# Scaling the class rows of an edge-routing stage: the low-part rows on ScalarE, the high-part rows alone on GpSimd

## The chip, the cores and the metric

The kernel runs on one core of one Trainium2 chip. The metric is the device time of one execution in microseconds (us). Three timed executions of the kernel before gave 576.59, 577.11 and 577.88 us, so the median is 577.11 us. Each core has a matrix engine (TensorE, PE in the profile), a vector engine (VectorE, DVE), ScalarE (ACT), GpSimd (POOL) and a queue engine (SyncE, SP). They run their own instruction lists in order and wait for each other by semaphores.

## What is computed

64 images become 65 tokens each of 64 features (a wavelet transform, a resize and a linear map, with a class token ahead). Then an attention-like block of four state-space layers, then a graph block with 4 experts over 262,144 edges. Cut to what matters here:

```python
h = tok_ref(x, W, b)                       # wavelet, resize, linear: [64, 64, 64]
h = concat([cls_tok, h], axis=1)           # [64, 65, 64], 4160 nodes
h = h + attn_ref(layernorm(h))             # four layers: y = gelu(...) + h; layernorm(y)
h = h + ffn_ref(layernorm(h), edge_index)
...
def ffn_ref(x, edge_index, ...):           # a graph attention gives each node its expert weights
    ...                                    # leaky_relu(a_src[src] + a_dst[dst]), softmax over the edges of dst
    agg = segment_sum(msg, dst)            # then a layer norm, the best 2 of 4 experts, softmax
    for ei in range(4):
        out += gate[ei] * (gelu(x @ W1[ei] + b1[ei]) @ W2[ei] + b2[ei])
```

Only edges whose source and destination are real nodes count one by one, and those have to be brought to the partition that holds their destination: partition p holds 33 nodes, its class. That is the routing that the change touches.

## The kernel before, in words

The program is written by hand, one instruction list for each engine; nothing is scheduled by a tool, so the order of the code is the order on the engine.

**Keys.** VectorE packs each edge into a key and takes the largest keys of each partition, 160 columns (`RCOLS`). For each column `c` it writes a one-hot row of 128 classes (L1170): `first_row(c)` is that row, a [128, 128] float16 view in `spread_room` whose elements lie 4 apart. TensorE counts the classes (L759) and its last matmul (L771) raises `cnt_ev`.

**Routing.** The 160 columns go in 10 groups of 16 (`RBLK`). For each column, TensorE multiplies a one-hot row scaled by the key with the column's rank steps, 128x193 values of sign (`rank_steps`), and adds into PSUM. The key is split into a high and a low part (`khi`, `klo`, by `key_parts` on GpSimd), so there are two scaled rows and two matmuls a column (L797 with the high row, L799 with the low row). Four pieces feed a group:

- GpSimd, `scale_rows`: 16 instructions write the low rows into `lo_rows` (L941; a ring of 6 groups in `late`), a drain, then 16 scale the one-hot rows by `khi` in place (L944), a drain that raises `scaled_ok`. From group 6 on it waits until the group that used the ring slot was routed (`v_used`).
- VectorE, `ranks_block`: 32 instructions of L1236 for two groups, then `rloc` (L1240), which raises `rank_ok` for each group.
- ScalarE, `rank_steps_act`: waits for `rank_ok`, then 16 Sign activations (L616) write the group's rank steps into one of two buffers. The last raises `pos_ok`.
- TensorE, `route_pe`: waits for `scaled_ok` and `pos_ok`, then 32 matmuls. The table `ROUTED_AT` puts group 0 behind the first layer's matmuls, two groups behind each of the next three, and groups 7, 8 and 9 behind the last linear map.

**The layers, beside the routing.** In each of four layers (`r` = 1 to 4) VectorE ends a layer norm by writing `u` (L906, five pieces); TensorE transposes it (L723); ScalarE copies the transposes out of PSUM (`evacuate_T`, L660); TensorE does the mixing and linear matmuls; VectorE meanwhile makes the ranks of two groups, then adds the mix into `xc` (L2068 to L2070); ScalarE takes the Gelu of it (L1850, two halves, with a table load ahead); VectorE adds that to `u` (L2074) and goes into the next layer norm (L893, L896), for which ScalarE takes the squares (L714) and the root (L716). ScalarE's list for such a layer is:

```python
evacuate_T(act, r)
rank_steps_act(act, 2 * r - 2, 0, RBLK)   # r = 1 to 5: 16 Signs, behind the wait for rank_ok
...                                       # r <= 4: Gelu, two halves
rank_steps_act(act, 2 * r - 1, 0, 10)     # 10 Signs
root(act, r + 1)                          # two squares, the root
rank_steps_act(act, 2 * r - 1, 10, RBLK)  # 6 Signs
```

At `r` = 5 both groups' 32 Signs stand together, ahead of the last squares. After it VectorE writes `u` once more, TensorE transposes it and makes the node table (L2006), SyncE stores it, and GpSimd gathers 164 columns of it by indirect DMA (L921), which with the ends (L1004) and the last sums fills the rest of the time.

Of the kernel before, what the change touches and what calls it, by code (L numbers as in the profile page):

```python
# [15 lines left out]
F16 = mybir.dt.float16  # L16
# [3 lines left out]
ALU = mybir.AluOpType  # L20
ACT = mybir.ActivationFunctionType
X = mybir.AxisListType.X

P = 128
# [6 lines left out]
HEADS, EXPERTS, HE = 4, 4, 16  # L31
# [41 lines left out]
RBLK = 16  # L73
LO_RING = 6
# [41 lines left out]
def tower(nc, x, cls_tok, tok_W, tok_b, Win, bin_, Wout, bout, A, Bm, Cm, Dm, W_gat, att_src, att_dst,  # L116
          b_gat, ln_gamma, ln_beta, W1, b1, W2, b2, edge_index, c_step, c_eye, c_before, c_pick, c_wave,
          c_waver, out):
    with ExitStack() as ctx:
        def sb(name, shape, dt=F32):  # L120
            return ctx.enter_context(nc.sbuf_tensor(name, shape, dt))
# [4 lines left out]
        def sem(name):  # L126
            return ctx.enter_context(nc.semaphore(name))
# [47 lines left out]
        spread_room = sb("spread_room", [P, ROOM])  # L175
# [43 lines left out]
        oh = sb("oh", [P, 2, BLK, P], F16)  # L219
# [37 lines left out]
        prep_free = EXPERTS * SLOTS * H - RBLK * STEP_W // 2  # L257
        rank_steps = [spread_room[:, prep_free:EXPERTS * SLOTS * H], key[:, 0:RBLK * STEP_W // 2]]
        rank_steps = [a.bitcast(F16).rearrange("p (j x) -> p j x", x=STEP_W) for a in rank_steps]
        lo_rows = late[:, 0:6 * RBLK * P // 2].bitcast(F16).rearrange("p (q j c) -> p q j c", q=LO_RING, j=RBLK)  # L260
        rloc, khi, klo = (key[:, 1600 + i * RCOLS:1600 + (i + 1) * RCOLS] for i in range(3))
        base_keep, start64 = key[:, ECOL + P:ECOL + 2 * P], key[:, ECOL + 2 * P:ECOL + 3 * P]
# [79 lines left out]
        prep_ev = sem("prep_evacuated")  # L342
# [20 lines left out]
        eye_ok = sem("half_identity_ready")  # L363
        nafter_ok = sem("not_behind_ready")
        scaled_ok = sem("class_rows_scaled")
        pos_ok = sem("rank_steps_spread")
        v_used = sem("keys_routed")
        more_ok = sem("more_columns_ready")
# [27 lines left out]
        hsum_st = sem("last_count_stored")  # L396
# [4 lines left out]
        nt_st = sem("node_rows_stored")  # L401
# [25 lines left out]
        pads_st = sem("pad_rows_stored")  # L427
# [35 lines left out]
        PREP_STEPS = 14  # L463
# [143 lines left out]
        def rank_steps_act(act, g, lo, hi):  # L607


            if lo == 0:  # L610
                act.wait_ge(rank_ok, g + 1)
                if g >= 2:
                    act.wait_ge(v_used, g - 1)
            for j in range(lo, hi):
                c = g * RBLK + j
                m = act.activation(rank_steps[g % 2][:, j, 0:CW + 1], halves[:, :], ACT.Sign, bias=rloc[:, c:c + 1],  # L616
                                   scale=-1.0)
            if hi == RBLK:
                m.then_inc(pos_ok, 1)
# [128 lines left out]
        def first_row(j):  # L748
            return ohs[:, j // HRUN, :, j % HRUN]
# [44 lines left out]
        def route_group(pe, hi_row, lo_rows_, steps):  # L794

            for j in range(RBLK):
                pe.matmul(bank6[:, 0:CW + 1], hi_row(j), steps[:, j, 0:CW + 1], start=False, stop=False,  # L797
                          skip_group_check=True)
                m = pe.matmul(bank6[:, 256:256 + CW + 1], lo_rows_[:, j, :], steps[:, j, 0:CW + 1], start=False, stop=False,  # L799
                              skip_group_check=True)  # L800
            m.then_inc(v_used, 1)

        def route_pe(pe, g):

            pe.wait_ge(scaled_ok, g + 1)
            pe.wait_ge(pos_ok, g + 1)
            route_group(pe, lambda j: first_row(g * RBLK + j), lo_rows[:, g % LO_RING], rank_steps[g % 2])

        def route_more_pe(pe):

# [113 lines left out]
        def key_parts(pool, at, n):  # L924

            hi, lo = khi[:, 0:n], klo[:, 0:n]
            pool.tensor_scalar(hi, at, -255.5, 1.0 / 512, ALU.add, ALU.mult)  # L927
            pool.drain()
            pool.tensor_scalar(hi, hi, MAGIC, -MAGIC, ALU.add, ALU.add)
            pool.drain()  # L930
            pool.tensor_scalar(lo, hi, -512.0, 0.0, ALU.mult, ALU.add)
            pool.drain()
            pool.tensor_tensor(lo, lo, at, ALU.add)
            pool.drain()
            pool.tensor_scalar(lo, lo, 0.5, 0.0, ALU.mult, ALU.add)
            pool.drain()

        def scale_rows(pool, hi_row, lo_rows_, c):

            for j in range(RBLK):  # L940
                pool.tensor_scalar(lo_rows_[:, j, :], hi_row(j), klo[:, c + j:c + j + 1], 0.0, ALU.mult, ALU.add)  # L941
            pool.drain()  # L942
            for j in range(RBLK):
                pool.tensor_scalar(hi_row(j), hi_row(j), khi[:, c + j:c + j + 1], 0.0, ALU.mult, ALU.add)  # L944
            pool.drain().then_inc(scaled_ok, 1)  # L945

        def first_rows_pool(pool, g):

            if g == 0:
                pool.wait_ge(cnt_ev, 1)  # L950
                key_parts(pool, lkey_tab[:, 0:RCOLS], RCOLS)
            if g >= LO_RING:
                pool.wait_ge(v_used, g - LO_RING + 1)
            scale_rows(pool, lambda j: first_row(g * RBLK + j), lo_rows[:, g % LO_RING], g * RBLK)

        def route_more_pool(pool):

            nbig = nc.gpsimd.value_load(ctl[0:1, 2:3], min_val=1, max_val=ECOL // BIG)
            with pool.If(nbig > R_BIG):
                with pool.Fori(R_BIG, nbig) as i:  # L960
                    await_then_pass(pool, more_ok, i - (R_BIG - 1), pool_passed)
                    key_parts(pool, rloc[:, BIG:2 * BIG], BIG)
                    for q in range(BIG // RBLK):
                        scale_rows(pool, lambda j: oh[:, q, j, :], lo_rows[:, q], q * RBLK)

        def chunk_pool(pool, t, first=False):

# [39 lines left out]
        def await_then_pass(eng, s, value, passed):  # L1007

            eng.wait_ge(s, value)
            eng.sem_inc(passed, 1)  # L1010
# [807 lines left out]
        def _(act):  # L1818
# [21 lines left out]
            for r in range(LAYERS + 2):  # L1840
                evacuate_T(act, r)
                if r >= 1:
                    rank_steps_act(act, 2 * r - 2, 0, RBLK)
                if r == LAYERS + 1:
                    rank_steps_act(act, 2 * r - 1, 0, RBLK)
                    route_more_act(act)
                if 1 <= r <= LAYERS:
                    for k, a in enumerate(HALVES):
                        act.wait_ge(y_ok, 2 * r - 1 + k)
                        act.activation(sq[:, a, :], xc[:, a, :], ACT.Gelu).then_inc(g_ok, 1)  # L1850
                    rank_steps_act(act, 2 * r - 1, 0, 10)
                    root(act, r + 1)
                    rank_steps_act(act, 2 * r - 1, 10, RBLK)
                if r == LAYERS:
                    root(act, r + 2)
# [42 lines left out]
        def _(pool):  # L1898
# [25 lines left out]
            for g in range(RCOLS // RBLK):  # L1924
                first_rows_pool(pool, g)
            route_more_pool(pool)

            pool.wait_ge(nt_st, 16 * 4)
# [24 lines left out]
        def _(pe):  # L1953
# [25 lines left out]
            for r in range(LAYERS + 2):  # L1979
                transposes(pe, r)  # L1980
                if r == 0:
                    places_pe(pe)
                for k in range(5):
                    pe.wait_ge(t_ev, 5 * r + k + 1)
                    if 1 <= r <= LAYERS:
                        for i in range(4 * k, min(4 * k + 4, PAIRS)):
                            m = mix(pe, r - 1, i)
                        if k == 4:
                            m.then_inc(mix_ok, 1)
                    if k >= 1:  # L1990
                        for i in range(4 * k - 4, 4 * k):
                            linear(pe, r, i)
                linear(pe, r, PAIRS - 1).then_inc(y_mm, 1)
                if r == 0:
                    clear_chunk_pe(pe)
                for g in ROUTED_AT[r]:
                    route_pe(pe, g)
                if r == LAYERS + 1:
                    route_more_pe(pe)
# [183 lines left out]
```

## Time and profile before

| | |
|---|---|
| median of the timed executions | 577.11 us (576.59 to 577.88) |
| the profiled execution, its own time | 574.89 us |
| its span, first to last instruction | 573.0 us |
| busy in the span: PE, DVE, ACT, POOL | 320.1, 477.4, 245.6, 371.0 us |
| mean granted TensorE clock | 0.68 of full speed |

The profiled execution took 1.9 us more than its span, and 2.2 us less than the median. The share of busy time is a mean over stages: until 109 us the keys are made, from 109 to 282 us the layers run beside the routing, from 286 us on GpSimd issues gathers. What a change in one stage is worth is read in that stage, from which wait ends last there. Line numbers (L941) are those of the kernel before.

### The profile page before, as it was taken

How to read it: one execution, taken by the hardware profiler on the slowest of the kernel's cores; microseconds unless marked ns; L12 is line 12 of the kernel's file. 1: busy time of each engine (PE TensorE's matmuls, PEld its weight loads, DVE VectorE, ACT ScalarE, POOL GpSimd, SP SyncE). 2: the span in 40 equal slices, each digit the busy share in tenths (PEclk: the TensorE clock that was granted, in tenths of full speed). 3: DMA queues.
4: the chain of work that ended last, by engine and by line, in shares of the span. 5: the costliest groups of instructions: out<-in, count | busy, mean ns of one | idle time of the engine just before them, and what ended most of it. 6: DMA issues, size and time to landing. Idle time of an engine off the chain costs nothing.

```text
span 573.0 us, 7940 instructions
## 1 busy us (share of the span) xinstructions
PE 320.1 (56%) x2164; PEld 258.9 (45%) x2164; DVE 477.4 (83%) x1579; ACT 245.6 (43%) x604; POOL 371.0 (65%) x549
## 2 busy tenths in 40 slices
PE   0596778785475665084899998897879100000000
PEld 0591668785465665074656565665757100000000
DVE  3997879869999999999779999999995699244886
ACT  0122220418685868555322228977892200000432
POOL 4060000499999999996077777777767778777710
PEclk9999657889596969577655555756786555555555
DMA  9600000030000000003153222222121583112011
GB/s 259 132 16 1 2 1 1 2 148 1 1 1 2 1 1 1 1 1 77 48 124 53 41 40 40 31 34 35 21 39 28 150 192 115 9 10 64 11 42 37
DMA packets 39242, 25.93 MB, mean 45 GB/s; under 512 B 33226, under 2 KB 37275, under 8 KB 37911
## 3 DMA queue, kind: packets, MB, share of 16 engines
q1 hardware_dynamic: 31143, 22.69, 14.8%
q0 software_dynamic: 6304, 2.43, 5.2%
q10 hardware_dynamic: 1744, 0.25, 0.3%
q8 instruction: 18, 0.29, 0.2%
q14 instruction: 33, 0.27, 0.2%
HBM read 13.99 MB, written 11.35 MB: 44 GB/s over the span
## 4 chain that ended last, share of the span: by engine, by line
POOL 58%; issue 24%; POOLq 6%; SPq 5%; DVE 3%; PE 2%; DMA 1%; DVEq 1%; ACT 0%
POOL late L921 29%; POOL spread_room L944 12%; POOL late L941 11%; POOL key L1004 5%; POOLq L945 2%; SPq L1728 2%; SPq L1736 2%; POOLq L1069 1%; POOLq L942 1%; PE wide L2006 1%; DVE spread_room L1358 1%; DMA b2r<-in_b 1%; SPq L1730 1%; DMA key<-scan_tab,endi 0%; PE bank L797 0%
## 5 line engine op out<-in xcount | busy, mean ns | idle before, releaser
L921 POOL DMA_INDIRECT late<-node_tab,srci x164 | 166.8, 1017 | 70.9 <-issue 70.9
L944 POOL TENSOR_SCALAR spread_room<-spread_room,key 128x128 f16<-128x128 f16 x160 | 82.3, 674 | 1.6 <-issue 1.6
L651 PEld LDWEIGHTS wide<-w,oh 128*128 128x128 f32 x264 | 52.7, 296 | 46.2 <-issue 33.8
L941 POOL TENSOR_SCALAR late<-spread_room,key 128x128 f16<-128x128 f16 x160 | 70.2, 464 | 2.3 <-issue 2.3
L557 ACT ACTIVATE spread_room<-wlin,iota 128x160 bf16<-128x160 bf16 x198 | 64.6, 421 | 0.4 <-DVEq L1481 0.4
L651 PE MATMUL wide<-w,oh 128*128 128x64 f32 x264 | 59.0, 395 | 5.2 <-ACT oh L690 5.2
L642 PE MATMUL wide<-uT,w 64*128 64x512 f32 (+1 forms) x72 | 58.6, 938 | 0.0
L723 PE MATMUL wide<-eye,u 128*128 128x128 f32 x112 | 22.7, 382 | 56.6 <-DVE u L906 56.2
L723 PEld LDWEIGHTS wide<-eye,u 128*128 128x128 f32 x112 | 19.5, 201 | 58.8 <-DVE u L906 57.6
L927 POOL TENSOR_SCALAR key<-tabs 128x160 f32<-128x160 f32 x1 | 0.3, 325 | 67.0 <-PE bank L771 67.0
L1236 DVE SCALAR_TENSOR_TENSOR oh<-iota,late,bank 128x128 f16<-128x128 f32 x160 | 43.7, 339 | 0.0
L690 ACT ACTIVATE oh<-wide,b1c 128x512 f32<-128x512 f32 (+1 forms) x36 | 23.2, 648 | 40.8 <-PE wide L642 40.8
L1591 DVE COPY_PREDICATED late<-tabs,bank 128x768 f32<-128x768 uint16 x33 | 33.7, 1021 | 2.5
L616 ACT ACTIVATE spread_room<-halves,key 128x193 f16<-128x193 f16 x80 | 28.3, 445 | 16.2 <-DVE key L1240 16.2
L1960 PE MATMUL wide<-waver,spread_room 96*96 96x32 f32 x128 | 20.7, 347 | 21.1 <-DMA pick<-c_pick 21.1
L517 DVE TENSOR_SCALAR spread_room<-bank 128x192 bf16<-128x192 bf16 x192 | 31.9, 245 | 0.2
L714 ACT ACTIVATE sq<-xc 128x1024 f32<-128x1024 f32 (+1 forms) x14 | 15.2, 1084 | 35.8 <-DVE xc L896 35.0
L1960 PEld LDWEIGHTS wide<-waver,spread_room 96*96 96x96 f32 x128 | 20.6, 280 | 21.1 <-DMA pick<-c_pick 21.1
L616 ACT ACTIVATE key<-halves,key 128x193 f16<-128x193 f16 x80 | 28.6, 443 | 0.0
L739 PE MATMUL wide<-wlin,uT 128*128 128x128 f32 x192 | 28.1, 300 | 0.0
L679 ACT ACTIVATE late<-late 128x512 f32<-128x512 f32 (+1 forms) x2 | 1.0, 522 | 62.7 <-DVEq L1611 62.7
L739 PEld LDWEIGHTS wide<-wlin,uT 128*128 128x128 f32 x192 | 25.6, 212 | 0.3
(358 smaller groups left out, 886.5 us busy)
## 6 DMA issues: line engine op xcount, KB each, us to landing
spread_room<-ye_tab SPq DMA_DIRECT2D x4, 1056.0 KB, 10.9
ye_tab<-oh SPq DMA_DIRECT2D x64, 64.0 KB
late<-node_tab,srci POOLq DMA_INDIRECT x164, 4.0
spread_room<-in_x SPq DMA_DIRECT2D x4, 576.0 KB, 10.5
late<-in_edge_index SPq DMA_DIRECT2D x2, 1024.0 KB, 6.4
tab_save<-tabs SPq DMA_DIRECT2D x1, 2048.0 KB, 6.3
scan_tab<-late SPq DMA_DIRECT2D x1, 1536.0 KB, 5.9
h<-h_tab SPq DMA_DIRECT2D x1, 1056.0 KB, 8.0
```

What stands on the lines that cost most here:

```text
L557: m = act.activation(hl[:, d], codes, ACT.Sign, bias=iota[:, d:d + 1], scale=-1.0)
L616: m = act.activation(rank_steps[g % 2][:, j, 0:CW + 1], halves[:, :], ACT.Sign, bias=rloc[:, c:c + 1], scale=-1.0)
L642: pe.matmul(wide[:, (k % 2) * 512:(k % 2) * 512 + n], w1[lo:lo + 64, e, :], rhs, start=True, stop=True).then_inc(hid_mm, 1)
L651: last = pe.matmul(wide[:, (2 + b) * 512 + H * r4:(2 + b) * 512 + H * r4 + H], hidT[:, b, P * r4:P * r4 + P], w2[:, e, :], start=True, sto ...
L723: last = (pe.transpose(wide[:, 128 * i:128 * i + 128], u[:, 2 * i:2 * i + 2, :], eye[:, :]) if i < 16 else pe.transpose(wide[0:64, 2048:20 ...
L739: return pe.matmul(wide[:, 128 * i:128 * i + 128], uT[:, i, :], wlin[:, w, :], start=True, stop=True)
L921: pool.indirect_dma_start(gath[:, l, :], None, node_tab, bass.IndirectOffsetOnAxis(ap=srci[:, l:l + 1], axis=0)).then_inc(signal, 16)
L941: pool.tensor_scalar(lo_rows_[:, j, :], hi_row(j), klo[:, c + j:c + j + 1], 0.0, ALU.mult, ALU.add)
L944: pool.tensor_scalar(hi_row(j), hi_row(j), khi[:, c + j:c + j + 1], 0.0, ALU.mult, ALU.add)
L1236: v.scalar_tensor_tensor(unused[:, j, :], iota[:, 0:P], cls[:, j:j + 1], base[:, :] if offsets is None else offsets, ALU.is_equal, ALU.mul ...
L1591: v.copy_predicated(adst[:, :, :], mid(place_m[:, s, :].bitcast(U16), HEADS), bc(node_dst[:, s, :], CW))
L1960: last = pe.matmul(wide[0:SIDE, (i % 4) * 512 + 32 * k:(i % 4) * 512 + 32 * k + 32], xs[:, 4 * i + k, :], waver[:, :], start=True, stop=True)
```

## The change

ScalarE now writes the low rows, one Copy with the scale `klo` ahead of each Sign. GpSimd writes only the high rows, into a new ring of six groups, `hi_rows`, that is contiguous and lies in the front of `spread_room`; the one-hot rows are no longer changed. TensorE reads `hi_rows`. GpSimd waits, ahead of the key parts, for the work that had used the front of `spread_room`; a new semaphore tells ScalarE that the key parts are there. The path for more than 160 columns (`route_more_pool`) computes as before.

```diff
+        hi_rows = spread_room[:, 0:LO_RING * RBLK * P // 2].bitcast(F16).rearrange("p (q j c) -> p q j c", q=LO_RING, j=RBLK)
...
+        parts_ok = sem("key_parts_ready")
...
                 act.wait_ge(rank_ok, g + 1)
                 if g >= 2:
                     act.wait_ge(v_used, g - 1)
+                act.wait_ge(parts_ok, 1)
             for j in range(lo, hi):
                 c = g * RBLK + j
+                act.activation(lo_rows[:, g % LO_RING, j, :], first_row(c), ACT.Copy, scale=klo[:, c:c + 1])
                 m = act.activation(rank_steps[g % 2][:, j, 0:CW + 1], halves[:, :], ACT.Sign, bias=rloc[:, c:c + 1],
                                    scale=-1.0)
...
-            route_group(pe, lambda j: first_row(g * RBLK + j), lo_rows[:, g % LO_RING], rank_steps[g % 2])
+            route_group(pe, lambda j: hi_rows[:, g % LO_RING, j, :], lo_rows[:, g % LO_RING], rank_steps[g % 2])
...
         def first_rows_pool(pool, g):
 
             if g == 0:
                 pool.wait_ge(cnt_ev, 1)
+                pool.wait_ge(prep_ev, PREP_STEPS)
+                pool.wait_ge(nt_st, 16)
+                pool.wait_ge(hsum_st, 16)
+                pool.wait_ge(pads_st, 16 * (EXPERTS + 1))
                 key_parts(pool, lkey_tab[:, 0:RCOLS], RCOLS)
+            if g == 0:
+                pool.sem_inc(parts_ok, 1)
             if g >= LO_RING:
                 pool.wait_ge(v_used, g - LO_RING + 1)
-            scale_rows(pool, lambda j: first_row(g * RBLK + j), lo_rows[:, g % LO_RING], g * RBLK)
+            for j in range(RBLK):
+                c = g * RBLK + j
+                pool.tensor_scalar(hi_rows[:, g % LO_RING, j, :], first_row(c), khi[:, c:c + 1], 0.0, ALU.mult, ALU.add)
+            pool.drain().then_inc(scaled_ok, 1)
```

ScalarE's list in a layer, from the last Signs of the first group over the Gelu (L1850) into the second group. Before (`late` holds the low rows, `halves` and `key` are the Sign's input and bias, `xc` the Gelu's input):

```order
L616 ACTIVATE spread_room<-halves,key 128x193 [waits keys_routed,ranks_ready]
L616 ACTIVATE spread_room<-halves,key 128x193 x15
L1850 ACT_TABLE_LOAD
L1850 ACTIVATE sq<-xc 128x1024 [waits mixed_summed]
L1850 ACTIVATE sq<-xc 128x1088 [waits mixed_summed]
L616 ACTIVATE key<-halves,key 128x193 [waits keys_routed,ranks_ready]
L616 ACTIVATE key<-halves,key 128x193 x9
```

And now, from the last pair of the first group on (L619 is the Copy, L620 the Sign, L1863 the Gelu):

```order
L619 ACTIVATE late<-spread_room,key 128x128
L620 ACTIVATE spread_room<-halves,key 128x193
L1863 ACT_TABLE_LOAD
L1863 ACTIVATE sq<-xc 128x1024 [waits mixed_summed]
L1863 ACTIVATE sq<-xc 128x1088 [waits mixed_summed]
L619 ACTIVATE late<-spread_room,key 128x128 [waits key_parts_ready,keys_routed,ranks_ready]
L620 ACTIVATE key<-halves,key 128x193
```

What moved: 16 Copies stand among the 16 Signs ahead of the Gelu's table load, 10 among the Signs behind it, and the first Copy of a group stands behind the wait for the ranks.

GpSimd's list from the key parts on. Before:

```order
L927 TENSOR_SCALAR key<-tabs 128x160 [waits counts_read]
L929 TENSOR_SCALAR key<-key 128x160
L931 TENSOR_SCALAR key<-key 128x160
L933 TENSOR_TENSOR key<-key,tabs 128x160
L935 TENSOR_SCALAR key<-key 128x160
L941 TENSOR_SCALAR late<-spread_room,key 128x128 x16
L944 TENSOR_SCALAR spread_room<-spread_room,key 128x128 x16
```

And now:

```order
L931 TENSOR_SCALAR key<-tabs 128x160 [waits last_count_stored,node_rows_stored,pad_rows_stored,prep_evacuated,counts_read]
L933 TENSOR_SCALAR key<-key 128x160
L935 TENSOR_SCALAR key<-key 128x160
L937 TENSOR_TENSOR key<-key,tabs 128x160
L939 TENSOR_SCALAR key<-key 128x160
L966 TENSOR_SCALAR spread_room<-spread_room,key 128x128 x96
L966 TENSOR_SCALAR spread_room<-spread_room,key 128x128 [waits keys_routed]
L966 TENSOR_SCALAR spread_room<-spread_room,key 128x128 x15
```

What moved: of 32 instructions a group, 16 are left, and the first six groups (96 instructions) still run without a wait for the routing.

## Rows read from the trace of the kernel before

**Rows 1.** The page's chain of waits that ended last: shares by engine, by line.

```profile
POOL 58%; issue 24%; POOLq 6%; SPq 5%; DVE 3%; PE 2%; DMA 1%; DVEq 1%; ACT 0%
POOL late L921 29%; POOL spread_room L944 12%; POOL late L941 11%; POOL key L1004 5%; POOLq L945 2%; SPq L1728 2%; SPq L1736 2%; POOLq L1069 1%; POOLq L942 1%; PE wide L2006 1%; DVE spread_room L1358 1%; DMA b2r<-in_b 1%; SPq L1730 1%; DMA key<-scan_tab,endi 0%; PE bank L797 0%
```

**Rows 2.** Waits from 105 to 285 us: waiter, releaser, us in total, times, longest.

```profile
ACT sq L714 <- DVE xc L896: 35.0, 9, 19.3
ACT uT L660 <- PE wide L723: 21.8, 22, 9.4
ACT spread_room L616 <- DVE key L1240: 16.2, 5, 3.7
PE bank L797 <- POOLq L945: 7.3, 1, 7.3
```

**Rows 3.** One stretch: busy us and instructions of PE, PEld, DVE, ACT, POOL; clock.

```profile
200.00:220.00 20.00, 14.02 (x114) 13.57 (x115) 18.91 (x85) 14.97 (x32) 19.44 (x43) 0.77 0.00 0
```

**Rows 4.** Timeline of PE behind the last group: start, us, line, [idle before <-releaser].

```profile
267.74 0.35 PE L797 MATMUL bank<-key,spread_room 128*128 128x193 f16 x1 [7.29 <-POOLq L945]
...
273.69 0.27 PE L725 MATMUL wide<-eye,u 128*64 128x128 f32 x1
274.83 4.58 PE L2006 MATMUL wide<-wg,uT 128*128 128x48 f32 x32 [0.87 <-ACT uT L664]
```

**Rows 5.** Timeline of DVE: the layer norm's output in layer 2 and the last.

```profile
177.29 3.03 DVE L906 TENSOR_TENSOR u<-xc,s 128x512 f32<-128x512 f32 x5
...
270.24 2.63 DVE L906 TENSOR_TENSOR u<-xc,s 128x512 f32<-128x512 f32 x5
```

**Rows 6.** Timeline of ACT in layer 2.

```profile
158.34 5.66 ACT L616 ACTIVATE spread_room<-halves,key 128x193 f16<-128x193 f16 x16 [3.14 <-DVE key L1240]
164.01 1.28 ACT L1850 ACT_TABLE_LOAD   x1
165.31 2.18 ACT L1850 ACTIVATE sq<-xc 128x1024 f32<-128x1024 f32 x2
167.39 3.56 ACT L616 ACTIVATE key<-halves,key 128x193 f16<-128x193 f16 x10
```

**Rows 7.** DVE in the same layer: the sum that needs the Gelu.

```profile
166.42 2.57 DVE L2074 TENSOR_TENSOR u<-u,sq 128x1024 f32<-128x1024 f32 x2
```

**Rows 8.** Groups by line and shape on ACT: busy, mean ns, idle before, releaser.

```profile
L1850 ACT ACTIVATE sq<-xc 128x1024 f32<-128x1024 f32 x4 | 4.2, 1062 | 0.5 <-DVE xc L2068 0.4
L616 ACT ACTIVATE spread_room<-halves,key 128x193 f16<-128x193 f16 x80 | 28.3, 445 | 16.2 <-DVE key L1240 16.2
L557 ACT ACTIVATE spread_room<-wlin,iota 128x160 bf16<-128x160 bf16 x198 | 64.6, 421 | 0.4 <-DVEq L1481 0.4
```

**Rows 9.** Timeline of ACT near the end: 17 Copies with a per-partition scale.

```profile
541.65 4.17 ACT L1371 ACTIVATE spread_room<-spread_room,u 128x64 f32<-128x64 f32 x17 [2.39 <-DVEq L1718]
```

**Rows 10.** Timeline of ACT: squares of layers 1 and 4 (first and last of four).

```profile
145.50 2.31 ACT L714 ACTIVATE sq<-xc 128x1024 f32<-128x1024 f32 x2 [1.92 <-DVE xc L896]
...
227.90 2.31 ACT L714 ACTIVATE sq<-xc 128x1024 f32<-128x1024 f32 x2 [1.93 <-DVE xc L896]
```

**Rows 11.** Timeline of ACT behind the last layer: second group of Signs, last squares.

```profile
257.36 5.64 ACT L616 ACTIVATE key<-halves,key 128x193 f16<-128x193 f16 x16
265.74 2.31 ACT L714 ACTIVATE sq<-xc 128x1024 f32<-128x1024 f32 x2 [2.74 <-DVE xc L896]
```

**Rows 12.** GpSimd: both groups by line, then one block of 16 in the timeline.

```profile
L944 POOL TENSOR_SCALAR spread_room<-spread_room,key 128x128 f16<-128x128 f16 x160 | 82.3, 674 | 1.6 <-issue 1.6
L941 POOL TENSOR_SCALAR late<-spread_room,key 128x128 f16<-128x128 f16 x160 | 70.2, 464 | 2.3 <-issue 2.3
...
155.45 5.65 POOL L941 TENSOR_SCALAR late<-spread_room,key 128x128 f16<-128x128 f16 x16 [0.20 <-issue]
```

**Rows 13.** Timeline of PE: transposes at the head of layer 2 and of the last.

```profile
150.73 3.68 PE L723 MATMUL wide<-eye,u 128*128 128x128 f32 x16 [11.72 <-DVE u L906]
...
244.46 3.67 PE L723 MATMUL wide<-eye,u 128*128 128x128 f32 x16 [21.32 <-DVE u L906]
```

More of the change, by code:

```diff
@@ L936, in key_parts, with scale_rows @@
             pool.drain()
-        def scale_rows(pool, hi_row, lo_rows_, c):
+        def scale_rows(pool, row, lo_rows_, hi_row, c):
             for j in range(RBLK):
-                pool.tensor_scalar(lo_rows_[:, j, :], hi_row(j), klo[:, c + j:c + j + 1], 0.0, ALU.mult, ALU.add)
+                pool.tensor_scalar(lo_rows_[:, j, :], row(j), klo[:, c + j:c + j + 1], 0.0, ALU.mult, ALU.add)
             pool.drain()
             for j in range(RBLK):
-                pool.tensor_scalar(hi_row(j), hi_row(j), khi[:, c + j:c + j + 1], 0.0, ALU.mult, ALU.add)
+                pool.tensor_scalar(hi_row(j), row(j), khi[:, c + j:c + j + 1], 0.0, ALU.mult, ALU.add)
             pool.drain().then_inc(scaled_ok, 1)
@@ L963, in route_more_pool @@
                     for q in range(BIG // RBLK):
-                        scale_rows(pool, lambda j: oh[:, q, j, :], lo_rows[:, q], q * RBLK)
+                        scale_rows(pool, lambda j: oh[:, q, j, :], lo_rows[:, q], lambda j: oh[:, q, j, :], q * RBLK)
         def chunk_pool(pool, t, first=False):
```

## The prediction

> **What bounds the kernel now.** Start with the chain of waits. It gives GpSimd 58% of the span, of which the two row-scaling lines L944 and L941 make 23% [rows 1]. Read alone, that says: halve GpSimd's scaling and some 60 us go. Do not stop there: a chain follows one path, and says nothing of how late the next path is.
>
> So read the waits of the stretch in which the scaling runs, 105 to 285 us. In all of it TensorE waits for GpSimd's scaling once, for 7.3 us, ahead of the last group [rows 2]. Everyone else waits for VectorE: ScalarE stands 35.0 us until `xc` is centred and 16.2 us until the ranks are there. The 21.8 us for TensorE's transposes come from `u`, again VectorE's. Then read a stretch of the windows: from 200 to 220 us VectorE is busy 18.91 of 20 us, GpSimd 19.44, ScalarE 14.97 [rows 3]. VectorE is the bound of the layers; GpSimd is full, but it works ahead, and only its last group is late.
>
> How late? The last group starts on TensorE at 267.74, and the transposes that need VectorE's last `u` end at 273.69 + 0.27 = 273.96 [rows 4]. VectorE ends that `u` at 270.24 + 2.63 = 272.87 [rows 5]. With GpSimd out of the way the transposes still end after 272.87. So all that the 7.3 us wait is worth is below 273.96 - 272.87 = 1.09 us; I take half, **0.5 us**.
>
> Last, read ScalarE's order in a layer, because that is where work is added. In layer 2 it ends the 16 Signs at 164.0, loads the Gelu's table at 164.01 with no idle time between, starts the Gelu at 165.31 and is through its first half about 1.06 later, at 166.4 [rows 6, 8]. VectorE starts the sum that needs it at 166.42 [rows 7]. ScalarE and VectorE thus meet here without slack. Ahead of the first Gelu halves of all four layers together ScalarE idles 0.5 us [rows 8].
>
> **What the change adds, on ScalarE.** 160 Copies of 128x128 float16 with a per-partition scale. The trace has no such shape; the price is the pitch of instructions that follow each other, not the duration of one, since they overlap. 80 Signs of 193 columns take 28.3 us, 0.353 each [rows 8]. 17 Copies with a per-partition scale of 64 columns take 4.17 us, 0.245 each [rows 9]. Between them lies (0.353 - 0.245) / 129 = 0.84 ns a column, so 128 columns come to 0.245 + 64 x 0.84 ns = **0.299 us**. The 160-column activations agree: 64.6 / 198 = 0.326 [rows 8], the line gives 0.325; they write runs of four elements apart, which costs nothing to be seen. The strided read of the one-hot rows is not in the trace for ScalarE. Bounds: 0.245 (as 64 columns) and 0.353 (as 193).
>
> The Trainium skill budgets more (ScalarE: Activation LUTs, section Rules for kernel authors): about 0.3 us an ACTIVATE and 0.83 ns an element, 0.41 us here as an estimate from that page. By it the sum below would end some 15 us higher. The rows do not agree for instructions in a row: 193 columns take 0.353 there, not 0.46.
>
> Now which of the Copies lie on the path. In a layer, 16 stand ahead of the Gelu and behind the wait for the ranks, so they can't use the idle time ahead of that wait (3.14 us in layer 2 [rows 6]). 10 stand between the Gelu and the squares. 6 stand behind the root; there TensorE's transposes and mixing, not ScalarE's evacuation, set the pace, and VectorE makes ranks meanwhile, so I cost them at nothing. If that cover were gone they would add 6 x 0.299 = 1.8 us a layer. Behind the last layer all 32 stand ahead of the last squares.
>
> - Gelu: 4 x 16 x 0.299 = 19.1, less 0.5 of idle time [rows 8] = 18.6 us.
> - Squares: 4 x 10 x 0.299 = 12.0. ScalarE idles 1.92 ahead of the squares of layer 1 and 1.93 in layer 4 [rows 10]; taken with the two between (somewhat less), 7.4 us. Left: 4.6 us. Both engines start here from the same Gelu, so this slack still stands when the Gelu is late.
> - Last squares: 32 x 0.299 = 9.6, less 2.74 of idle time [rows 11] = 6.9 us.
>
> Together 136 x 0.299 - 10.6 = **30.1 us** later.
>
> **What it removes, on GpSimd.** 160 of 320 instructions. A block of 16 strided reads with contiguous writes takes 5.65 us undisturbed [rows 12], the form of all 10 blocks now; the mean with disturbance is 70.2 / 10 = 7.0. Six groups run without a wait, in some 42 us; the other four each wait for the group six before to be routed, which happens at the latest in layer 3, while groups 7 to 9 are wanted only behind layer 4. So GpSimd leaves the path: -0.5 us, as above. The added waits ahead of the key parts cost nothing: on TensorE the matmuls that raise `cnt_ev` stand behind its own wait for the last prepared weights, and the stores of zeros are among the first of SyncE's list. And the one-hot rows aren't overwritten, so no reader has to be waited for.
>
> GpSimd and VectorE disturb each other: `u` takes 3.03 us with GpSimd busy and 2.63 at the end [rows 5]. With GpSimd idle more, four such passes lie on the path behind its work (layers 2 to 4 and the second norm behind layer 4): 4 x 0.4 = **-1.6 us**, between 0 and 3.
>
> The Trainium skill has the mechanism (SBUF — State Buffer, section SBUF: two separate sides): VectorE and GpSimd lock a shared port pair for a whole instruction, and ScalarE has its own ports. What `u` gains agrees with it; it makes the Copies free of contention, not short.
>
> **TensorE** issues the same matmuls, from contiguous rows. It idles longer ahead of the transposes, but these start slow already: 3.68 us behind 11.72 us of idle time, 3.67 behind 21.32 [rows 13]. More idle time costs nothing there.
>
> **The sum.** 30.1 - 0.5 - 1.6 = 28.0 us. The profiled execution took 574.89 us, 2.2 less than the median of 577.11; it becomes 602.9, and the median **605**. All behind `u`, the gathers too, shifts by the same amount. With 0.245 a Copy: 33.3 - 10.6 - 2.1 = 20.6, or 597.7. With 0.353: 48.0 - 12.7 = 35.3, or 612.4.
>
> **Rivals.**
>
> 1. *The Copies hide, and the kernel gets faster.* ScalarE's idle time of 35.0 + 21.8 + 16.2 = 73 us [rows 2] is more than 160 x 0.299 = 47.8. If the layers had 4.8 us of slack ahead of each Gelu, only -0.5 - 1.6 would be left: 575.0. That amount of slack is the point that decides; the rows show 0.5 for four layers. The idle time lies behind waits that the Copies stand behind too. 5%.
> 2. *Two functions in turn don't overlap.* Then each pays its duration, not its pitch: a Sign 0.445 [rows 8], 0.092 more, and a Copy 0.299 + 0.092. 136 x 0.483 - 12.7 = 53.0 us: 630. Against it: the Signs behind a Gelu start at 167.39, before the Gelu ends at 165.31 + 2.18 = 167.49 [rows 6]. 6%.
> 3. *GpSimd stays late, and nothing moves*: the wait for `keys_routed` would have to hold its last group. It waits for group 3, routed in layer 3, two layers before group 9 is wanted. A change of about 0: 577. 2%.
>
> **How the numbers follow.** The forecast has 87%. Its bounds give 597.7 to 612.4; with the 0 to 3 us of VectorE's relief and a microsecond of scatter, 596 to 614, which leaves out rivals 1 to 3 and a little of the forecast's ends. A measurement of this kernel can tell about 0.2% (1.2 us) from no change. Faster 5%, the same 2%, slower 93%.
>
> **What would show it.** Right, if in the new profile: Copy and Sign together take about 0.65 us in a row; the Gelu's table load follows the 16th Sign at once in every layer; VectorE waits some 4 us for ScalarE ahead of L2074 in each layer and about 1 us at L900; the last squares follow the 32nd Sign without idle time; GpSimd's last block ends in layer 4 at the latest; the time from one layer's squares to the next grows from (227.90 - 145.50) / 3 = 27.5 us [rows 10] to some 33. Wrong, if the pair's pitch is far from 0.65, if VectorE has no wait for the Gelu, or if GpSimd ends last again.

## The result, and the profile of the changed kernel

The changed kernel takes 601.18 us (median of 4, 600.5 to 602.59) where the kernel before takes 576.85 us (median of 4 on the same chip): a ratio of 1.0424, 95% interval 1.0378 to 1.0470. (The ratios leave out an execution more than 1.5% above its kernel's fastest, as one of experiment 3 and two of experiment 8 are; medians and counts have them in.) It is **slower by 24 us**, on the side and by the mechanism that was forecast; the forecast time of 605.0 us is 4 us too high. The profiled execution took 600.94 us, with a span of 599.1 us against 573.0, so 26.1 us are to be found between the two traces.

First the waits of the changed kernel from 105 to 315 us that bear on the change (waiter, releaser, us in total, times, longest). In this kernel L619 is the Copy, L620 the Sign, L718 the squares, L1863 the Gelu; VectorE's L904 and L2087 read the squares and the Gelu:

```profile
POOL spread_room L966 <- PE bank L803: 30.6, 2, 18.4
PE bank L801 <- ACT spread_room L620: 21.3, 5, 7.6
DVE u L2087 <- ACT sq L1863: 16.9, 4, 5.0
ACT late L619 <- DVE key L1253: 14.9, 5, 4.3
DVE s L904 <- ACT sq L718: 10.3, 5, 7.1
DVE u L2069 <- PE wide L744: 3.2, 1, 3.2
```

The third and the fifth line are the loss. Before, VectorE, which bounds the layers, stood idle ahead of these two lines for 0.5 and 0.2 us in all, the last number of each row (125 to 272 us):

```profile
L900 DVE TENSOR_REDUCE s<-sq 128x16 f32<-128x1024 f32 (+1 forms) x12 | 15.0, 1251 | 0.2
L2074 DVE TENSOR_TENSOR u<-u,sq 128x1024 f32<-128x1024 f32 (+1 forms) x8 | 10.3, 1325 | 0.5
```

Now it stands 16.9 + 10.3 = 27.2 us for ScalarE. In the waits of the changed kernel, the second line shows TensorE's new wait for the Signs, a consequence; the wait for GpSimd's last group [rows 2] is gone. GpSimd now waits for TensorE instead (30.6 us) and loses nothing by it.

ScalarE's timeline in layer 1 shows why (start, us, line, [idle before <-releaser]):

```profile
132.61 0.41 ACT L619 ACTIVATE late<-spread_room,key 128x128 f16<-128x128 f16 x1 [4.32 <-DVE key L1253]
...
142.28 0.40 ACT L619 ACTIVATE late<-spread_room,key 128x128 f16<-128x128 f16 x1
...
143.05 1.28 ACT L1863 ACT_TABLE_LOAD   x1
144.34 2.06 ACT L1863 ACTIVATE sq<-xc 128x1024 f32<-128x1024 f32 x2
```

Sixteen Copies and Signs in turn take 143.05 - 132.61 = 10.44 us, 0.6525 a pair. With 0.353 for the Sign [rows 8] a Copy costs **0.2995 us**, though its own row says 0.40: they overlap. (Layers 2 to 4 take 10.47 or 10.48 us for the sixteen pairs.) The table load follows at once, where the Signs alone took 5.66 us [rows 6]. VectorE's row in this layer; before, it had no wait at this place [rows 7, of layer 2]:

```profile
145.43 2.92 DVE L2087 TENSOR_TENSOR u<-u,sq 128x1024 f32<-128x1024 f32 x2 [4.13 <-ACT sq L1863]
```

The other three layers show 2.98, 4.97 and 4.85 us. In layer 2, with 2.98, VectorE had also stood 1.34 + 0.79 us for TensorE, so all four together were held up by 16.9 + 2.1 = 19.0 us, which is 4 x 16 x 0.2995 = 19.2.

Behind the last layer the 32 pairs stand ahead of the last squares (ScalarE, then VectorE):

```profile
293.60 0.39 ACT L619 ACTIVATE late<-spread_room,key 128x128 f16<-128x128 f16 x1
...
294.24 2.04 ACT L718 ACTIVATE sq<-xc 128x1024 f32<-128x1024 f32 x2
```

```profile
295.31 2.42 DVE L904 TENSOR_REDUCE s<-sq 128x16 f32<-128x1024 f32 x2 [7.06 <-ACT sq L718]
...
298.59 2.63 DVE L910 TENSOR_TENSOR u<-xc,s 128x512 f32<-128x512 f32 x5
```

The squares had 2.74 us of slack [rows 11] and have none. GpSimd's last block shows that it is through in layer 3, waiting for a place in the ring:

```profile
205.18 5.62 POOL L966 TENSOR_SCALAR spread_room<-spread_room,key 128x128 f16<-128x128 f16 x16 [12.24 <-PE bank L803]
```

The 26.1 us, as the shift of one row after another (the change's start less that of before):

| what has passed | shift, us | gained or lost there |
|---|---|---|
| `u` ahead of layer 1 (L2069; 122.66 before) | +1.65 | +1.65 |
| squares of layer 4 (250.52; 227.90 before [rows 10]) | +22.62 | +21.0 |
| squares of the second norm (261.28; 239.05 before) | +22.23 | -0.4 |
| last squares (294.24; 265.74 before [rows 11]) | +28.50 | +6.3 |
| end of the span | +26.1 | -2.4 |

From layer 1's squares (152.78) to layer 4's a layer takes 97.74 / 3 = 32.6 us. The +1.65 has no Copy in it, as the first starts at 132.61 us. It is TensorE's: half arises in small matmuls whose results VectorE copies (waits of 1.71, 0.34 and 1.35 us, before 1.30, none and 0.84), half in its 32 linear matmuls, for which VectorE waits 3.19 us (before 2.37) and which took 5.37 us before. TensorE in the changed kernel:

```profile
117.84 6.07 PE L743 MATMUL wide<-wlin,uT 128*128 128x128 f32 x32
```

The granted clock was 0.50 from 116 to 120 us and 0.66 from 120 to 124 (0.64 and 0.93 before). At the end it was the other way round: the node table's matmuls took 3.77 us against 4.58 [rows 4]. I come back to this clock below.

### The profile page after: what moved, and what is told of

Same layout as the page of the kernel before. It is cut to its first block, busy times and chain, and to the rows that moved or that the text cites. A ratio compares the mean times of both kernels' runs of the same rounds, so it can differ in the third digit from the quotient of the medians.

```text
span 599.1 us, 7934 instructions
## 1 busy us (share of the span) xinstructions
PE 327.1 (55%) x2164; PEld 264.9 (44%) x2164; DVE 474.9 (79%) x1579; ACT 290.5 (48%) x764; POOL 285.1 (48%) x389
## 4 chain that ended last, share of the span: by engine, by line
POOL 32%; DVE 21%; ACT 16%; issue 13%; PE 9%; DVEq 5%; DMA 2%; POOLq 1%; SPq 0%; ACTq 0%
POOL late L925 27%; ACT late L619 5%; POOL key L1017 5%; ACT key L620 3%; ACT spread_room L620 3%; PE wide L743 2%; DVE oh L1249 2%; DVE key L1092 2%; PE wide L727 2%; DVE tabs L1145 2%; DVEq L1148 2%; DVE spread_room L1183 2%; PE bank L735 2%; DVE key L1088 1%; DVE u L910 1%
## 5 line engine op out<-in xcount | busy, mean ns | idle before, releaser
L966 POOL TENSOR_SCALAR spread_room<-spread_room,key 128x128 f16<-128x128 f16 x160 | 67.4, 451 | 32.2 <-PE bank L803 30.6
L619 ACT ACTIVATE late<-spread_room,key 128x128 f16<-128x128 f16 x160 | 63.5, 397 | 14.9 <-DVE key L1253 14.9
L655 PEld LDWEIGHTS wide<-w,oh 128*128 128x128 f32 x264 | 49.9, 281 | 45.8 <-issue 32.6
L655 PE MATMUL wide<-w,oh 128*128 128x64 f32 x264 | 56.0, 379 | 6.7 <-ACT oh L694 6.7
L646 PE MATMUL wide<-uT,w 64*128 64x512 f32 (+1 forms) x72 | 56.0, 901 | 0.0
L620 ACT ACTIVATE key<-halves,key 128x193 f16<-128x193 f16 x80 | 35.7, 447 | 0.0
L620 ACT ACTIVATE spread_room<-halves,key 128x193 f16<-128x193 f16 x80 | 35.7, 446 | 0.0
L801 PE MATMUL bank<-spread_room 128*128 128x193 f16 x80 | 20.5, 313 | 21.3 <-ACT spread_room L620 21.3
L743 PEld LDWEIGHTS wide<-wlin,uT 128*128 128x128 f32 x192 | 26.1, 215 | 0.3
```

Source lines behind the costliest of these rows:

```text
L619: act.activation(lo_rows[:, g % LO_RING, j, :], first_row(c), ACT.Copy, scale=klo[:, c:c + 1])
L646: pe.matmul(wide[:, (k % 2) * 512:(k % 2) * 512 + n], w1[lo:lo + 64, e, :], rhs, start=True, stop=True).then_inc(hid_mm, 1)
L655: last = pe.matmul(wide[:, (2 + b) * 512 + H * r4:(2 + b) * 512 + H * r4 + H], hidT[:, b, P * r4:P * r4 + P], w2[:, e, :], start=True, sto ...
L743: return pe.matmul(wide[:, 128 * i:128 * i + 128], uT[:, i, :], wlin[:, w, :], start=True, stop=True)
L966: pool.tensor_scalar(hi_rows[:, g % LO_RING, j, :], first_row(c), khi[:, c:c + 1], 0.0, ALU.mult, ALU.add)
```

## The experiments

Each is an edit of the changed kernel, except where another base is named. Medians and ratios are against the kernel before on the same chip (575.5 us for the first four, 576.5 for the others).

**1. No Copies, GpSimd's relief alone.**

```diff
-                act.activation(lo_rows[:, g % LO_RING, j, :], first_row(c), ACT.Copy, scale=klo[:, c:c + 1])
...
-            route_group(pe, lambda j: hi_rows[:, g % LO_RING, j, :], lo_rows[:, g % LO_RING], rank_steps[g % 2])
+            route_group(pe, lambda j: hi_rows[:, g % LO_RING, j, :], zero_rows, rank_steps[g % 2])
```

> The changed kernel without ScalarE's Copies: nobody writes the low rows, and TensorE multiplies a tile of zeros in their place (the low part of the keys is left out, so sources are wrong; instructions elsewhere are as many). Theory (ScalarE's Copies make all of the loss, and GpSimd's halved work is worth no more than its late last group and a little relief of VectorE): 576.9 - 0.5 - 1.6, some 575, within 573 to 577. Rival A (the loss comes from the new ring, its waits or TensorE's reads): some 601. Rival B (GpSimd's 23% of the chain of waits is worth its length): below 560.

Measured: 576.35 us (10 runs), ratio 1.0001 (0.9970 to 1.0032). Without the Copies the loss is gone. But the relief of GpSimd, which I had put at some 2 us, does not show in the time either; the interval leaves it 1.7 us at most. TensorE's timeline behind the last group, then VectorE's copy of the node table:

```profile
264.61 0.23 PE L822 MATMUL bank<-zero_h,eye_h 128*128 128x128 f16 x1
269.28 3.68 PE L727 MATMUL wide<-eye,u 128*128 128x128 f32 x16 [4.45 <-DVE u L910]
272.75 0.42 PE L729 MATMUL wide<-eye,u 128*64 128x128 f32 x1
273.80 7.06 PE L2019 MATMUL wide<-wg,uT 128*128 128x48 f32 x32 [0.63 <-ACT uT L668]
```

```profile
281.45 0.66 DVE L2106 COPY sq<-wide 128x480 f32<-128x480 f32 x1 [4.75 <-PE wide L2021]
```

VectorE's last `u` starts at 268.54, 1.7 us earlier than before [rows 5]: that is the relief. But the routing is done at 264.8 us and TensorE stands idle for 4.45 us. Then the transposes take 3.68 us (1.92 before, where the routing ran right up to them) and the node table's matmuls 7.06 (4.58 before [rows 4]). That gives the gain back.

**2. The Copies undone, GpSimd writes both rings.**

```diff
-                act.activation(lo_rows[:, g % LO_RING, j, :], first_row(c), ACT.Copy, scale=klo[:, c:c + 1])
...
             for j in range(RBLK):
                 c = g * RBLK + j
+                pool.tensor_scalar(lo_rows[:, g % LO_RING, j, :], first_row(c), klo[:, c:c + 1], 0.0, ALU.mult, ALU.add)
+            for j in range(RBLK):
+                c = g * RBLK + j
                 pool.tensor_scalar(hi_rows[:, g % LO_RING, j, :], first_row(c), khi[:, c:c + 1], 0.0, ALU.mult, ALU.add)
```

> The contiguous ring alone: GpSimd writes the low and the high rows, both into rings; ScalarE writes none. Theory: 20 blocks of 16, 5.65 to 7.0 us each, from 111 us on, end between 224 and 252 us, ahead of the 260 at which TensorE wants the last group; gain 0.5 us or so, no change to be measured: 574 to 577.5. Rival (the ring and the added waits cost time): near 601.

Measured: 580.77 us, ratio 1.0106 (1.0072 to 1.0139): a miss, slower by 5 to 6 us. GpSimd's last block ends at 254.0 us and no group is late, so the ring does what it should. The rows show +1.3 us ahead of layer 1 (TensorE's linear matmuls 5.72 us), +1.74 us in layer 4, where VectorE waits 0.96 and 0.78 us for TensorE (its mixing took 3.52 us, before 1.90), and `u` at 3.00 to 3.17 us, with GpSimd scaling beside it, in the last three norms of the layers (2.84 to 2.94 before). Together that is some 3.6 us. Of the 5.2 us between the two spans, 3.9 stand ahead of the last `u`, and 1.3 behind it. None of it was tried by itself; what causes it stays open.

**3. The same 160 Copies, moved ahead of the wait for the ranks.** The even groups' 16 Copies stand ahead of `rank_ok`, in ScalarE's idle time; the odd groups' stay among the Signs.

```diff
+                act.wait_ge(parts_ok, 1)
+                if g % 2 == 0:
+                    if g >= LO_RING:
+                        act.wait_ge(v_used, g - LO_RING + 1)
+                    for j in range(RBLK):
+                        c = g * RBLK + j
+                        act.activation(lo_rows[:, g % LO_RING, j, :], first_row(c), ACT.Copy, scale=klo[:, c:c + 1])
                 act.wait_ge(rank_ok, g + 1)
...
-                act.activation(lo_rows[:, g % LO_RING, j, :], first_row(c), ACT.Copy, scale=klo[:, c:c + 1])
+                if g % 2:
+                    act.activation(lo_rows[:, g % LO_RING, j, :], first_row(c), ACT.Copy, scale=klo[:, c:c + 1])
```

> The changed kernel with the 16 Copies of each even group ahead of the wait for the ranks, where ScalarE idles (4.3 us in layer 1, some 2.6 in layers 2 to 4, 2.9 behind the last). Theory (what counts is whether a Copy stands behind that wait): the 16.9 us that VectorE waits for the Gelu fall to some 7, the 7.1 us ahead of the last squares to some 4: 601.2 - 12.7, some 588.5, within 586 to 592. Rival (the number of Copies counts, not their place): 601.

Measured: 588.26 us, ratio 1.0247 (1.0214 to 1.0280). The same number of instructions, and the loss against the kernel before is 12.8 us by the medians in place of 24.3. The waits of this kernel (its trace is of the shortest of four executions, 582.6 us):

```profile
DVE s L911 <- ACT sq L725: 7.8, 5, 4.4
DVE u L2094 <- ACT sq L1870: 5.2, 4, 2.5
```

The wait for the Gelu falls from 16.9 to 5.2 us, that for the squares from 10.3 to 7.8: what counts is where a Copy stands, not that it is there.

**4. 96 Copies, all in idle time.** Groups 0 and 1 ahead of layer 1; then the even group's 8 ahead of the ranks' wait, 5 ahead of the squares and 3 behind the root. GpSimd does the low rows of groups 3, 5, 7 and 9.

```diff
...
+                if r == 0:
+                    act.wait_ge(parts_ok, 1)
+                    low_rows_act(act, 0, 0, RBLK)
+                    low_rows_act(act, 1, 0, RBLK)
+                if 1 <= r <= LAYERS:
+                    low_rows_act(act, 2 * r, 0, 8)
...
+                    low_rows_act(act, 2 * r, 8, 13)
...
+                    low_rows_act(act, 2 * r, 13, RBLK)
...
```

> ScalarE writes the low rows of groups 0, 1, 2, 4, 6, 8 (96 Copies), all where it idles: 32 behind the first transposes (11 us idle), and in each layer 8 ahead of the wait for the ranks, 5 ahead of the second Signs, 3 behind the root. GpSimd writes the low rows of groups 3, 5, 7, 9 and all high rows. Theory: no Copy on the path, GpSimd done early; 574 to 577, perhaps a little faster than before. Rival (each Copy costs 24.3 / 160 = 0.15 us wherever it stands): 96 x 0.15 = 14.6, so 591.

Measured: 577.02 us (12 runs), ratio 1.0023 (0.9999 to 1.0047). VectorE's waits for the Gelu are 0.2 us in all, for the squares none: VectorE no longer waits for any of the ninety-six Copies. Like the first experiment it gains nothing either, and its end has the same rows: transposes 3.68, node table 7.06, VectorE waiting 4.8.

**5. Half of the Copies, in the change's own places.** ScalarE scales the even groups' low rows only, GpSimd the odd groups'.

```diff
+                if g % 2 == 0:
+                    act.activation(lo_rows[:, g % LO_RING, j, :], first_row(c), ACT.Copy, scale=klo[:, c:c + 1])
...
+            for j in range(RBLK if g % 2 else 0):
+                c = g * RBLK + j
+                pool.tensor_scalar(lo_rows[:, g % LO_RING, j, :], first_row(c), klo[:, c:c + 1], 0.0, ALU.mult, ALU.add)
```

> ScalarE scales the low rows of groups 0, 2, 4, 6 and 8 alone, in their place of the change (ahead of the Gelus and behind the 32nd pair); GpSimd scales high and low rows of the odd groups. So the 16 Copies ahead of the Gelus of layers 1 to 4 stay, the 10 ahead of the squares of layers 1 to 4 and half of the 32 ahead of the last squares go. Theory (a Copy costs 0.2995 us wherever it stands between the last work that VectorE has in hand and the function that it waits for): the Gelu waits keep their 16.9, the squares' waits in the layers go back to zero, the last squares are late by 16 x 0.2995 - 2.74 = 2.05: 575.5 + 16.9 + 2.05 + about 1 = 595 (593 to 598). Rival (the cost goes by the number of Copies, half of them half of the loss): 575.5 + 13 = 588. Rival (the loss comes from GpSimd's missing low rows, whose work it takes back here for half of the groups): 588 too, with the Gelu waits at half.

Measured: 595.71 us, ratio 1.0309 (1.0256 to 1.0362). Half of the Copies go and 5 to 6 us of the 24 come back. The waits:

```profile
DVE u L2091 <- ACT sq L1867: 19.1, 4, 5.0
DVE sq L2110 <- PE wide L2025: 4.3, 1, 4.3
DVE s L905 <- ACT sq L719: 2.3, 1, 2.3
```

The Gelu's wait stays (19.1 is the 4 x 16 x 0.2995 without TensorE's part), the squares' waits in the layers are gone, the last squares are late by 2.3 (2.05 expected). Both rivals fall: the time is not 588, and the wait for the Gelu is not halved. The trace is of the longest of five executions (600.95 us). In it VectorE also waits 4.3 us for the node table (1.6 before), whose matmuls run at a granted clock of 0.50 from 295 us on; this too comes back in experiment 8.

**6. Five more Copies a group, into a tile that nobody reads.**

```diff
+                if j < 5:
+                    act.activation(spare[:, g % 2, j, :], first_row(c), ACT.Copy, scale=klo[:, c:c + 1])
```

> The changed kernel with five more Copies per group ahead of the first five pairs, into a spare tile that nobody reads. Ahead of the Gelu in layers 1 to 4 stand five more of them (the even group's), 20 in all; ahead of the squares of layers 1 to 4 five more (the odd group's), 20; ahead of the last squares ten. Theory: all 50 stand on the path, 50 x 0.2995 = 15.0 us: 601.2 + 15.0 = 616 (614 to 618), with VectorE's waits for the Gelus at 16.9 + 6.0 = 22.9 and for the squares at 10.3 + 9.0 = 19.3. Rival (a Copy overlaps with what follows and ScalarE is not what ends the waits): 601 to 604.

Measured: 615.83 us, ratio 1.0677 (1.0623 to 1.0730); 616 was expected. Against the kernel before that is 39.4 us in place of 24.3, so the 50 Copies cost 15.0. The waits, 23.1 where 22.9 was expected and 19.5 for 19.3:

```profile
DVE u L2090 <- ACT sq L1866: 23.1, 4, 6.4
DVE s L907 <- ACT sq L721: 19.5, 5, 10.1
```

**7. The Copies read contiguous rows.**

```diff
-                act.activation(lo_rows[:, g % LO_RING, j, :], first_row(c), ACT.Copy, scale=klo[:, c:c + 1])
+                act.activation(lo_rows[:, g % LO_RING, j, :], iota_h[:, 0:P], ACT.Copy, scale=klo[:, c:c + 1])
...
-            route_group(pe, lambda j: hi_rows[:, g % LO_RING, j, :], lo_rows[:, g % LO_RING], rank_steps[g % 2])
+            route_group(pe, lambda j: hi_rows[:, g % LO_RING, j, :], zero_rows, rank_steps[g % 2])
```

> The changed kernel with the Copies reading a contiguous fp16 row in place of the class rows, whose elements lie 8 bytes apart; they write a spare tile that stays out of the routing, whose low rows are zero, so the keys' low part is left out. Theory (0.2995 us is the pitch of a 128-wide instruction on ScalarE between its neighbours, whatever its stride): pair pitch 0.65, the waits for the Gelus 16.9 in all, 601 us. Rival (the stride of the rows costs the Copies part of their time): a pair pitch below 0.60, and 74 Copies on the path by 0.05 us or more, 597 or less.

The edit needs no spare tile: the Copies write the low rows' ring, and TensorE reads zeros in its place. Measured in one execution: 596.81 us. ScalarE's timeline in layer 1:

```profile
128.35 0.40 ACT L620 ACTIVATE late<-iota_h,key 128x128 f16<-128x128 f16 x1 [4.04 <-DVE key L1254]
...
138.70 1.28 ACT L1864 ACT_TABLE_LOAD   x1
```

The pair's pitch is 10.35 / 16 = 0.647 us against 0.6525: a stride of 8 bytes costs a Copy 0.006 us, next to nothing (0.008 in layers 2 and 3, with 10.34 us against 10.48 and 10.47). The 4.4 us by which the run is shorter than the changed kernel's median, in which I had put the rival's mark, are ahead of the first Copy: it starts at 128.35 and not at 132.61. VectorE waits 0.76 us for the linear matmuls ahead of layer 1, not 3.19, as the granted clock is 1.00 from 116 to 124 us there. So the time by itself would have misled; the pitch decides for the theory.

**8. The Copies of experiment 4, and TensorE kept busy.** Forty-eight matmuls of zeros between the last group's routing and the last transposes, added to the kernel of experiment 4:

```diff
...
+            for j in range(48):
+                pe.matmul(bank6[:, 0:CW + 1], zero_h[:, :], rank_steps[1][:, 0, 0:CW + 1], start=False, stop=False,
+                          skip_group_check=True)
             pe.matmul(bank6[:, 0:P], eye_h[:, :], zero_h[:, :], start=False, stop=True,
                       skip_group_check=True).then_inc(route_mm, 1)
```

> The kernel with 96 of the Copies in ScalarE's idle time, plus 48 matmuls of zeros on TensorE between the last group's routing (which ends there at 265.0 us) and the last transposes (269.7 us); they add zero to the bank that is routed into. Theory (the gain of 1.3 us in VectorE's last normalization is given back because TensorE, idle for 4.5 us ahead of the transposes, runs them and the node table's matmuls at its lower clock level): with the zeros in that gap the transposes take about 1.9 us as before (3.68 without), the node table's matmuls 3.8 to 4.6 us (7.06 without), VectorE's wait for them falls from 4.8 to about 1.5 us, and the time is 577.0 - 3 = 574 (572.5 to 575.5), at or under the kernel before. Rival (the matmuls are slow there for another reason): still 7 us, 577.

Measured: 576.15 us (12 runs, 571.89 to 580.85), ratio 0.9969 (0.9932 to 1.0007). TensorE's timeline at the end (the view cuts off the first 27 of the 48 zeros, which begin at 265.57 us), then its windows (busy us and instructions of PE, PEld, DVE, ACT, POOL; granted clock; DMA share, GB/s):

```profile
267.82 1.91 PE L829 MATMUL bank<-key,zero_h 128*128 128x193 f16 x21
269.57 0.22 PE L831 MATMUL bank<-zero_h,eye_h 128*128 128x128 f16 x1
270.25 2.46 PE L733 MATMUL wide<-eye,u 128*128 128x128 f32 x16 [0.46 <-DVE u L919]
272.55 0.27 PE L735 MATMUL wide<-eye,u 128*64 128x128 f32 x1
273.55 3.77 PE L2039 MATMUL wide<-wg,uT 128*128 128x48 f32 x32 [0.73 <-ACT uT L674]
```

```profile
265.00:270.00 5.00, 4.79 (x58) 4.55 (x55) 4.47 (x5) 2.49 (x3) 0.00 (x0) 1.00 0.37 107
270.00:275.00 5.00, 4.02 (x30) 3.20 (x31) 4.54 (x12) 3.83 (x6) 0.00 (x0) 1.00 0.00 0
```

The same two stretches in experiment 4:

```profile
265.00:270.00 5.00, 0.53 (x6) 0.37 (x4) 4.47 (x6) 1.98 (x3) 0.00 (x0) 0.78 0.25 67
270.00:275.00 5.00, 4.37 (x21) 3.92 (x20) 4.46 (x13) 3.33 (x6) 0.00 (x0) 0.50 0.01 3
```

With the zeros the granted clock stays at 1.00 until 275 us (2.4 GHz) where it had gone to 0.50 (1.2 GHz) behind the idle stretch; the node table's matmuls take 3.77 us for 7.06, the transposes 2.46 for 3.68, and VectorE no longer waits for them. In the traces the first gather starts at 283.64 for 287.76. The ratio falls from 1.0023 to 0.9969, some 3 us as expected, though the intervals (0.9999 to 1.0047 and 0.9932 to 1.0007) overlap a little, so the times by themselves hardly part the two kernels, and the rows carry the proof. The median lies 0.65 us above the expected range, that of the ten executions behind the ratio (574.7) inside it. The expected 1.9 us for the transposes was a miss: they wait 0.46 us for `u` and take 2.46, at a granted clock of 1.00. Against the kernel before it is 0.3% shorter, which its interval doesn't part from none.

## Why the prediction came out as it did

**The bound, and GpSimd's share: right.** The chain of waits gave GpSimd 58% [rows 1]; halving its scaling brought no gain that the times show (experiment 1). The 0.5 us for its last group was half of a bound of 1.09, by choice, and no run shows it alone; in the changed kernel the transposes end 0.76 us behind `u`, 0.3 us less than before.

**The price of a Copy: right.** 0.299 forecast from the pitch of Signs and narrower Copies [rows 8, 9], 0.2995 measured; 50 more Copies cost what 50 x 0.2995 says (experiment 6). The Trainium skill (ScalarE: Activation LUTs, section What ACT_TABLE_LOAD costs) states 186 ns and 0.833 ns a column, about 93 ns more for a per-partition operand, and that ACTIVATEs in a row overlap by about 93 ns. By that page a Copy here would be, as an estimate, 0.386 us long and 0.293 in a row; the trace has 0.40 and 0.2995 and agrees within 4%.

**Which Copies lie on the path: right.** The 16 ahead of each Gelu do (experiments 3 and 5), of the 10 ahead of the squares only what goes beyond the slack, of the last 32 all but 2.74 us. Of the rivals, "the Copies hide" falls by the waits (27.2 us), "two functions don't overlap" by the pitch, "nothing moves" by the time. The sum's error is in sizes, and in two terms that it did not have:

| term of the sum | forecast, us | measured, us |
|---|---|---|
| Gelu, 4 layers | 18.6 | 16.9, and 2.1 of wait for TensorE in its place |
| squares, 4 layers | 4.6 | 3.2 (0.37, 0.76, 1.04, 1.04) |
| last squares | 6.9 | 7.06 waited, 6.3 as a shift |
| VectorE's relief from GpSimd | -1.6 | about -2.6 (busy time, below) |
| GpSimd leaves the path | -0.5 | in the end's -2.4 |
| TensorE's clock ahead of layer 1 | not in the sum | +1.65 |
| TensorE's clock at the end | not in the sum | about -0.8, in the end's -2.4 |

The squares' 3.2 has a reason that the rows show. In layers 3 and 4 VectorE waits 1.04 us, about as forecast. In layers 1 and 2, where GpSimd still scales, its own sum with the Gelu and its centring (L2087 and L900) take 5.53 and 5.14 us for 4.86 in layer 3, and it comes to the squares later by just what is missing: 1.04 - 0.67 = 0.37 and 1.04 - 0.28 = 0.76.

The relief: VectorE's instructions from layer 1 to the last norm are shorter by some 2.6 us, as the 28 pieces of `u` take 15.3 us for 16.4, and two small 128x32 steps of the ranks 1.8 for 3.3. That is inside the forecast's range, 0 to 3; in experiment 1 the last `u` comes 1.7 us earlier. That GpSimd's absence causes it is argued from these rows and not tried by itself. In the profiles the sum gives 28.0 for 26.1; the medians differ by only 24.3, since the profile of before was taken from a run 2 us under its median. That the sum is not further off is in part luck: the clock's +1.65 and -0.8, which it did not have, and its misses of -1.4 (squares) and -1.0 (relief) go against each other.

**The step that missed: "More idle time costs nothing there", for TensorE.** The rows behind it are transposes that are slow already after 11.72 us of idle time [rows 13]. For the transposes in the layers that held (3.67 and 3.68 us again in layers 2 to 4). At the end it doesn't: there the routing of the last group had run right ahead of them, and where GpSimd is no longer late, that cover is gone, 4.45 us of idle time appear, and transposes and node table run at the lower clock level (experiments 1 and 4: VectorE waits 4.8 us for the node table, before 1.6). In the changed kernel itself this cost stays hidden: ScalarE is so late that the last group is routed from 294.5 to 299.6 us, once more right ahead of the transposes (2.16 us). So the step was wrong, and that the time did not show it is luck; it shows as soon as the Copies are taken off the path, and it is why the version without loss is no gain.

**The signs named in advance.** The pair's pitch (0.65), the table load right behind the 16th Sign, VectorE's waits of some 4 and 1 us, the last squares right behind the 32nd Sign, and the layer's 33 us (32.6) came as named. GpSimd's last block ended in layer 3, one layer earlier than the latest named.

## What to carry to other kernels

Before you move work onto an engine with idle time, ask where in its order the idle time lies: what it spends in a wait is of no use to work that stands behind that wait. The same 160 instructions cost 24 us among the Signs and 13 with half of them moved ahead of a wait, and 96 placed in the gaps cost nothing that VectorE waits for. A pitch from rows of the same engine, not a row's duration, priced this work to 2% (0.299 us; 0.294 to 0.302 by layer and place). And an engine with the largest share of the chain may be late by a microsecond at most: look at how far the next path is behind it before you relieve it.

## What was not expected of the hardware

TensorE's clock level decides several microseconds in places where VectorE waits for it, and it hangs on what TensorE did just before. Behind 4.5 us of idle time 32 matmuls of the node table took 7.06 us at a granted clock of 0.50; with zeros multiplied in that gap they took 3.77, at 1.00. The Trainium skill (TensorE: Matmul & The Clock Gate, Part 1) says that the throttled level is the default and activity releases it; experiment 8 agrees. The linear maps ahead of layer 1, the same work in all kernels, took 3.7 us with the clock at 1.00, and 5.37 to 6.07 below it, with what stands behind them 1.65 us later or up to 2.3 us earlier than in the profile of before. What sets the level there no run here shows, and each kernel has one profile: a difference of this size between two profiles is not to be put down to a change without more. And a 128-column Copy on ScalarE that reads elements 8 bytes apart is only 0.006 to 0.008 us longer in a row than one that reads them side by side.
